# Attention and top-4 experts on one core: GpSimd's order, VectorE's first diagonal blocks, ranks from bfloat16 counts

### What does this kernel compute?

```python
def reference(x, ctx_512, L0_ffn_router_w, L0_ffn_gate_w, L0_ffn_up_w, L0_ffn_down_w):
    def _L0_xattn_ref(q, k, v):
        ...
        scores = jnp.einsum('bkgsd,bktd->bkgst', qh, kh) * scale
        attn = jax.nn.softmax(scores, axis=-1) / DROPOUT
        out = jnp.einsum('bkgst,bktd->bkgsd', attn, vh)
        return out.transpose(0, 3, 1, 2, 4).reshape(b, s, E)

    def _L0_ffn_ref(hidden_states, router_w, gate_w, up_w, down_w):
        ...
        logits = x @ router_w.T
        probs = jax.nn.softmax(logits.astype(jnp.float32), axis=-1)
        rw, sel = jax.lax.top_k(probs, TOP_K)
        rw = rw / jnp.sum(rw, axis=-1, keepdims=True)

        def body(acc, expert):
            gw, uw, dw, e = expert
            w_tok = jnp.sum(jnp.where(sel == e, rw, 0.0), axis=-1)
            h = jax.nn.silu(x @ gw.T) * (x @ uw.T)
            y = h @ dw.T
            return (acc + w_tok[:, None] * y, None)
        ...
    x = x + _L0_xattn_ref(_layernorm(x, axis=-1), ctx_512, ctx_512)
    x = x + _L0_ffn_ref(_layernorm(x, axis=-1), L0_ffn_router_w, L0_ffn_gate_w, L0_ffn_up_w, L0_ffn_down_w)
    return x
```

### Which lines change?

GpSimd makes the first variance before it waits for the constants, the second one turn later, and those of turns 0 and 3 behind the low keys, the first scatter and the addition; the row names are written one turn earlier, at the end of a turn, the last two together. In the opening VectorE does its first layer norm around the constants, and writes the diagonal blocks of sequence 0 itself from the parts of the keys, in place of four transfers; the low keys of sequence 0 have a semaphore of their own. The rank adds counts of all rows before it (bfloat16, kept by VectorE, times a matrix of ones) in place of the float32 histogram row. Of the last four loads of results two are issued by ScalarE.

```diff
@@ -175,6 +175,9 @@
         rt = sb("rt", [P, CH, E])
         identr = sb("identr", [P, P], F32R)
         reached = sb("reached", [P, P], BF16)
+        every = sb("every", [P, P], BF16)
+        regions = sb("regions", [P, E], BF16)
+        sofar = sb("sofar", [P, TOP_K, E], BF16)
         x2 = sb("x2", [P, B, H])
         ctx = sb("ctx", [P, B, KVH * D])
         vals = sb("vals", [P, UNROLL, KVH, VC])
@@ -211,7 +214,7 @@
         hot = sb("hot", [P, 2, TOP_K, E], BF16)
         at = sb("at", [P, TOP_K, E])
         pos = sb("pos", [P, UNROLL, TOP_K], U32)
-        hist = sb("hist", [1, B + 1, E])
+        hist = sb("hist", [1, B, E])
 
         krest = krows[:, :, :, :].rearrange("p b q t -> p (b q t)")[:, RING * ROW:RING * ROW + 3 * B * E]
         taken, reach, left = (krest[:, m * B * E:(m + 1) * B * E].rearrange("p (b e) -> p b e", e=E) for m in range(3))
@@ -266,6 +269,7 @@
         blank_in = [sem(f"blank_in{r}") for r in range(UNROLL)]
         zeroed_v, zeroed_p = sem("zeroed_v"), sem("zeroed_p")
         krows_v = Steps(sem("krows_v"), "high low rows")
+        first_low = sem("first_low")
         kdiag_in = [sem(f"kdiag_in{r}") for r in range(UNROLL)]
         norm1_v = Steps(sem("norm1_v"), "stats0 stats1 stats2 stats3 aggr0 aggr1 aggr2 aggr3 ve sq corr rstd shift")
         seed1_p = sem("seed1_p")
@@ -285,7 +289,7 @@
         xnt_done, xnt_copied, logits_done = sem("xnt_done"), sem("xnt_copied"), sem("logits_done")
         choose_v = Steps(sem("choose_v"), "top idx hot")
         tops_kept = sem("tops_kept")
-        rank_done = sem("rank_done")
+        rank_done, counted = sem("rank_done"), sem("counted")
         hist_kept = sem("hist_kept")
         place_v = Steps(sem("place_v"), "at pos")
         scattered = [sem(f"scattered{r}") for r in range(UNROLL)]
@@ -308,7 +312,7 @@
         waited = sem("waited")
 
         block = stack.enter_context(nc.Block())
-        zero, one, end = Idx(0, 0), Idx(0, 1), Idx(0, B - 1)
+        zero, end = Idx(0, 0), Idx(0, B - 1)
 
         def attention(eng, turn):
 
@@ -398,8 +402,6 @@
             load_query_rows(Idx(0, 1))
             sp.dma_start(ctx[:, :, :], ctx_rows.rearrange("b t c -> t b c")).then_inc(ctx_in, 16)
             load_keys(1)
-            sp.wait_ge(zeroed_v, 1)
-            diagonal(Idx(0, 0))
             load_query_rows(Idx(0, 2))
             load_x(2)
             diagonal(Idx(0, 1))
@@ -472,7 +474,7 @@
                         sp.wait_ge(y_out[t.slot], t.turns(16, 16))
                         alone(sp)
                 if b.k == B - 1:
-                    for k in range(TOP_K):
+                    for k in range(TOP_K // 2):
                         sp.dma_start(res[:, b.slot, k, :], res_v[b.k, :, k * H:(k + 1) * H]).then_inc(last_in[k], 16)
                     return
                 sp.dma_start(res[:, b.slot, :, :].rearrange("p k h -> p (k h)"),
@@ -583,10 +585,14 @@
                 pe.wait_ge(choose_v.sem, choose_v.at("hot", b))
                 if live(b.plus(-1)):
                     pe.wait_ge(hist_kept, b.times(1))
+                    pe.wait_ge(counted, b.times(1))
+                else:
+                    pe.wait_ge(zeroed_v, 8)
                 for k in range(TOP_K):
                     nc.tensor.matmul(rank_ps, reached[:, :], hot[:, b.k % 2, k, :], start=k == 0, stop=False)
-                nc.tensor.matmul(rank_ps, ones[0:1, :], hist[0:1, b.one(), :].rearrange("p o e -> p (o e)"),
-                                 start=False, stop=True).then_inc(rank_done, 1)
+                for k in range(TOP_K):
+                    nc.tensor.matmul(rank_ps, every[:, :], sofar[:, k, :], start=False, stop=False)
+                nc.tensor.matmul(rank_ps, every[:, :], regions[:, :], start=False, stop=True).then_inc(rank_done, 1)
 
             def keep_busy(n, to):
 
@@ -621,7 +627,7 @@
                             pe.wait_ge(max_taken, KVH * B)
                         keep_busy(BUSY_AT[(b.k, u)], max_ps[0])
 
-            pe.wait_ge(zeroed_v, 5)
+            pe.wait_ge(zeroed_v, 4)
             keep_busy(BUSY_FIRST, pv_ps)
             pe.wait_ge(const_in, 16)
             pe.wait_ge(router_in, 16)
@@ -630,7 +636,7 @@
 
             pe.wait_ge(hist_kept, B)
             pe.wait_ge(sums_copied, NQ * B)
-            nc.tensor.matmul(ps[:, 6, :], ones[0:1, :], hist[0:1, 1:B + 1, :].rearrange("p b e -> p (b e)"),
+            nc.tensor.matmul(ps[:, 6, :], ones[0:1, :], hist[0:1, :, :].rearrange("p b e -> p (b e)"),
                              start=True, stop=True).then_inc(hist_t, 1)
             keep_busy(BUSY_EXPERTS, max_ps[0])
 
@@ -719,10 +725,21 @@
 
             def join_parts(c):
 
-                raw = chunk_keys(c)
+                done = 0 if c else NQ * S
+                raw = chunk_keys(c)[:, done:]
                 dve.wait_ge(krows_v.sem, krows_v.at("low", Idx(0, c)))
-                nc.vector.scalar_tensor_tensor(raw.bitcast(F32R), khigh[:, :].bitcast(F32), cst[:, C_SPLIT:C_SPLIT + 1], raw,
+                nc.vector.scalar_tensor_tensor(raw.bitcast(F32R), khigh[:, done:].bitcast(F32), cst[:, C_SPLIT:C_SPLIT + 1], raw,
                                                ALU.mult, ALU.add).then_inc(krows_v.sem, 1)
+
+            def first_diagonal():
+
+                dve.wait_ge(first_low, 1)
+                dve.wait_ge(zeroed_v, 1)
+                for j in range(QUAD):
+                    rows = slice(32 * j, 32 * j + 32)
+                    high = khigh[rows, 0:NQ * S].bitcast(F32).rearrange("p (q t) -> p q t", q=NQ)
+                    nc.vector.scalar_tensor_tensor(kdiag[rows, 0, :, j, :], high, cst[rows, C_SPLIT:C_SPLIT + 1], krows[rows, 0, :, :],
+                                                   ALU.mult, ALU.add).then_inc(kdiag_in[0], 16)
 
             def norm1(c, name):
 
@@ -838,7 +855,7 @@
                     w("idx")
                     if live(b.plus(-2)):
                         alone(dve)
-                        dve.wait_ge(place_v.sem, place_v.at("at", b.plus(-2)))
+                        dve.wait_ge(counted, b.times(1, -1))
                     sel = topidx[:, b.k % 2, 0:TOP_K].unsqueeze(2).broadcast_to([P, TOP_K, E])
                     nc.vector.tensor_tensor(hot[:, b.k % 2, :, :], sel, iota.unsqueeze(1).broadcast_to([P, TOP_K, E]),
                                             ALU.is_equal).then_inc(inc, 1)
@@ -862,6 +879,14 @@
                     dve.wait_ge(place_v.sem, place_v.at("at", b))
                     with nc.allow_low_precision(reason="one term isn't zero, and it is a whole number"):
                         nc.vector.reduce_sum(pos[:, b.slot, :], at[:, :, :], AX).then_inc(place_v.sem, 1)
+
+            def count(b):
+
+                dve.wait_ge(rank_done, b.times(1, 1))
+                if live(b.plus(-1)):
+                    alone(dve)
+                    dve.wait_ge(counted, b.times(1))
+                nc.vector.tensor_tensor(sofar[:, :, :], sofar[:, :, :], hot[:, b.k % 2, :, :], ALU.add).then_inc(counted, 1)
 
             def turn(b):
 
@@ -889,6 +914,7 @@
                         do(places, b3, "at")
                     if u == 2:
                         do(places, b3, "pos")
+                        do(count, b3)
                     if u == 4:
                         do(reciprocals, b1, 1)
                         do(divide, b1, 1)
@@ -903,15 +929,19 @@
                         do(choose, b2, "hot")
 
             high_keys(0)
+            for name in norm1_v.names[:-4]:
+                norm1(0, name)
             dve.wait_ge(const_in, 16)
             nc.vector.tensor_copy(identr[:, :], ident).then_inc(zeroed_v, 1)
+            for name in norm1_v.names[-4:]:
+                norm1(0, name)
+            first_diagonal()
+            join_parts(0)
             nc.vector.tensor_copy(reached[:, :], cst[:, C_REACHED:C_REACHED + P]).then_inc(zeroed_v, 1)
-            nc.vector.tensor_copy(hist[0:1, 0, :], cst[0:1, C_START:C_START + E]).then_inc(zeroed_v, 1)
-            dve.wait_ge(zeroed_v, 6)
-            for name in norm1_v.names:
-                if name == "sq":
-                    join_parts(0)
-                norm1(0, name)
+            nc.vector.memset(every[:, :], 1.0).then_inc(zeroed_v, 1)
+            nc.vector.memset(sofar[:, :, :], 0.0).then_inc(zeroed_v, 1)
+            nc.vector.tensor_copy(regions[:, :], cst[:, C_START:C_START + E]).then_inc(zeroed_v, 1)
+            dve.wait_ge(zeroed_v, 8)
             for name in norm1_v.names[:-4]:
                 norm1(1, name)
             attention(dve, turn)
@@ -1140,7 +1170,7 @@
             def keep_counts(b):
 
                 act.wait_ge(place_v.sem, place_v.at("at", b))
-                nc.scalar.copy(hist[0:1, b.plus(1).one(), :].rearrange("p o e -> p (o e)"), rank_ps[0:1, :]).then_inc(hist_kept, 1)
+                nc.scalar.copy(hist[0:1, b.one(), :].rearrange("p o e -> p (o e)"), rank_ps[0:1, :]).then_inc(hist_kept, 1)
 
             def turn(b):
                 for u in range(KVH):
```

(33 more changed lines are left out.)

### Where does the old version spend its time?

One profiled execution on the slowest core, in us unless ns is written; L12 is line 12 of the kernel. 1 busy time (PEld: TensorE's weight loads), 2 busy tenths in 40 slices (PEclk: granted clock), 3 DMA queues, 4 the chain that ended last, 5 costly groups with the idle time before them and its releaser, 6 DMA issues.

```text
span 365.3 us, 10044 instructions
## 1 busy us (share of the span) xinstructions
PE 320.7 (88%) x2109; PEld 247.4 (68%) x2110; DVE 272.4 (75%) x1050; ACT 261.6 (72%) x737; POOL 216.1 (59%) x269
## 2 busy tenths in 40 slices
PE   0798989699999999999988689999999988989950
PEld 0564555466666666666555578999998977979940
DVE  5679999578888888888564557776656967887874
ACT  1158888589999999998855546777777766767740
POOL 1524231756666766665676407777776666776770
PEclk9989999989999999999997889999999999999995
DMA  7769811122676699621222355656667778777643
GB/s 249 182 196 314 274 30 31 47 75 89 200 218 209 185 302 273 184 88 60 76 75 91 100 152 151 200 179 190 198 208 261 232 250 260 250 233 226 206 141 120
DMA packets 46214, 63.97 MB, mean 175 GB/s; under 512 B 9683, under 2 KB 36702, under 8 KB 46176
## 3 DMA queue, kind: packets, MB, share of 16 engines
q1 hardware_dynamic: 38544, 46.47, 43.2%
q0 software_dynamic: 7632, 17.07, 13.4%
HBM read 37.93 MB, written 27.53 MB: 179 GB/s over the span
## 4 chain that ended last, share of the span: by engine, by line
PE 63%; issue 12%; DVE 8%; POOL 8%; DMA 6%; ACT 2%; POOLq 1%; SPq 0%; DVEq 0%; ACTq 0%
PE ps L666 14%; PE ps L532 8%; PE ps L555 6%; PE ps L542 6%; PE ps L660 5%; PE ps L507 4%; POOL slots L1251 4%; PE ps L687 3%; PE ps L564 3%; PE ps L684 3%; PE ps L672 3%; PE ps L685 3%; DMA results<-probs,dest 2%; DMA cst<-const 2%; DVE qrow L771 2%
## 5 line engine op out<-in xcount | busy, mean ns | idle before, releaser
L1300 POOL DMA_INDIRECT results<-probs,dest x95 | 100.6, 1059 | 49.7 <-issue 26.2
L771 DVE TENSOR_REDUCE qrow<-ps 128x4 fp32r<-128x512 f32 x128 | 87.1, 685 | 17.9 <-PE ps L532 17.1
L1251 POOL DMA_INDIRECT slots<-slotrow,pos x64 | 64.7, 1011 | 36.5 <-issue 21.5
L1102 ACT ACTIVATE probs<-ps 128x512 f32<-128x512 f32 x128 | 74.8, 598 | 9.8 <-PE ps L542 8.7
L666 PE MATMUL ps<-guw,probs 128*128 (+1 forms) x380 | 78.1, 329 | 0.0
L532 PE MATMUL ps<-scoring 128*128 128x512 f32 x128 | 60.7, 474 | 5.6 <-DVE qrow L771 4.8
L666 PEld LDWEIGHTS ps<-guw,probs 128*128 128x128 f32 x380 | 59.9, 191 | 0.1
L542 PE MATMUL ps<-scoring 128*128 128x512 f32 x128 | 51.7, 406 | 0.1
L532 PEld LDWEIGHTS ps<-scoring 128*128 128x128 f32 x128 | 24.6, 193 | 37.0 <-DVE qrow L771 24.8
L1018 DVE TENSOR_TENSOR probs<-probs,ps 128x96 f32<-128x96 f32 x95 | 24.1, 253 | 31.1 <-ACT probs L1183 28.2
L1189 ACT COPY probs<-ps 128x256 f32<-128x256 f32 x95 | 35.4, 373 | 13.8 <-PE ps L687 8.6
(11 more groups left out here) (119 smaller groups left out, 619.1 us busy)
## 6 DMA issues: line engine op xcount, KB each, us to landing
krows<-slots SPq DMA_DIRECT2D x95, 132.0 KB
qrow<-results SPq DMA_DIRECT2D x15, 512.0 KB, 4.1
guw<-gate_up SPq DMA_DIRECT2D x16, 384.0 KB
slots<-cst SPq DMA_DIRECT2D x4, 1056.0 KB, 9.9
dw<-down SPq DMA_DIRECT2D x8, 384.0 KB
krows<-ctx_k SPq DMA_DIRECT2D x4, 512.0 KB, 4.7
x<-x_in_dram SPq DMA_DIRECT2D x4, 512.0 KB, 5.0
xn<-x_by_group SPq DMA_DIRECT2D x16, 128.0 KB, 2.9
```

The lines of the kernel that those rows point to most:

```text
L771: nc.vector.reduce_max(qrow[:, b.slot, q, g, :, 3, 0], max_ps[u % 2].rearrange("p (j t) -> p j t", t=S), AX).then_inc(max_taken, 1)
L1102: nc.scalar.activation(probs[:, h, :], exp_ps[h % 2], ACT.Exp, scale=SCALE).then_inc(exp_taken, 1)
L1251: nc.gpsimd.indirect_dma_start(slots, bass.IndirectOffsetOnAxis(pos[:, b.slot, k:k + 1], 0), slotrow[:, b.slot, :], None).then_inc(scatter ...
L1300: nc.gpsimd.indirect_dma_start(results, bass.IndirectOffsetOnAxis(dest[:, t.slot:t.slot + 1], 0), yout[:, t.slot, :], None, bounds_check=N ...
```

### How fast was the old version?

| what | us |
|---|---|
| time, median of 3 (lowest to highest) | 365.33 (363.32 to 365.61) |
| profiled execution: its own time, its span | 367.11, 365.3 |
| TensorE busy in 0:10, 10:25 (granted clock) | 0.85 (1.00), 12.49 (0.89) |
| TensorE busy in 25:100, 100:185 (clock) | 67.92 (0.98), 84.66 (1.00) |
| TensorE busy in 60:72, 72:82 (clock) | 8.70 (1.00), 9.95 (0.83) |
| TensorE busy in 185:215, 215:350 (clock) | 24.16 (0.83), 128.80 (1.00) |
| VectorE busy in 25:100, 100:185, 185:215 | 64.02, 68.58, 15.93 |
| GpSimd busy in 25:100, 100:185, 185:215 | 34.90, 56.88, 15.19 |
| rank at 57.6 us: four bfloat16 products, float32 pair | 0.27, 0.40 |
| last results: four issues from 357.44, four sums from 359.76 | 1.75, 2.25 |

### What happened to the run time?

Change in run time: -2.4%.

| | before | changed |
|---|---|---|
| median, us (lowest to highest) | 365.47 (363.32 to 367.58) | 357.70 (356.59 to 359.05) |
| profiled execution: its own time, its span | 367.11, 365.3 | 359.05, 357.2 |

The ratio is 0.9755, with an interval of 0.9713 to 0.9797. The kernel became faster by 2.0 to 2.9%.

The account below looks back on a forecast made before the run. Most attention turns were taken as TensorE-bound, with gains at four edges: opening, turn 0, turn 3, drain. Terms 2 + 1 + 1 + 2.8 + 0.7 + 2 + 0.2 = 9.7 us, 9 kept: 356.3 us, range 352.5 to 361.

Parts of the forecast that it names:

- Step 1: Opening: with variances first and the second seed late, transposes follow the warm-up, about 2 us, perhaps 1 us more from the clock.
- the term of 1 us: Opening: perhaps 1 us more, since the granted clock need not fall after the idle time.
- Step 2: Turn 0: with low keys first, the key addition no longer waits for a low part queued behind a variance; 1 us.
- Step 3: Turn 3: addition issued first, so VectorE's wait goes, 2.8 us, plus about 0.7 us of the low clock that followed.
- the clock term: Turn 3: about 0.7 us from the low clock (0.83) that followed VectorE's wait.
- Step 4: Ranks, attention turns: nine bfloat16 products cost about the same as four and a float32 one; VectorE's added count is hidden.
- Step 5: Drain, GpSimd the chain: 0.8 us for naming rows, three times, less 0.4 us for two names moved together; 2 us.
- Step 6: End of the kernel: the two queues give 0.2 us.

### Why was the prediction right, and where its terms were off?

**The main cause.** GpSimd works its list in order, and in the kernel before pieces that waited or that nobody needed yet stood ahead of pieces that others waited for. The change reorders that list. In the opening TensorE's wait of 2.14 us for the query's low part goes, in turn 3 VectorE's wait of 2.78 us for the addition, and in the drain the gaps of about 0.9 us behind the namings, between scatters. GpSimd's timeline in the kernel before, turns 0 and 3, shows the pattern:

```profile
32.31 1.01 POOL L1223 TENSOR_TENSOR seed<-ve,neghalf 128x4 f32<-128x4 f32 x1 [7.42 <-DVE ve L745]
33.31 1.21 POOL L1217 TENSOR_SCALAR krows<-krows,cst 128x1024 f32<-128x1024 f32 x1
...
64.32 1.02 POOL L1223 TENSOR_TENSOR seed<-ve,neghalf 128x4 f32<-128x4 f32 x1 [6.79 <-DVE ve L745]
65.29 0.19 POOL L1262 COPY slotrow<-cst 128x4 f32<-128x4 f32 x1
66.56 1.22 POOL L1251 DMA_INDIRECT slots<-slotrow,pos  x1 [1.08 <-issue]
67.81 0.74 POOL L342 TENSOR_TENSOR x<-x,att 128x256 f32<-128x256 f32 x1
```

GpSimd stands for VectorE's variance, and the low keys of turn 0 and the addition of turn 3 come only behind it.

Moving only the variances of turns 0 and 3 behind the low keys, the first scatter and the addition gave a ratio of 0.9894 (0.9866 to 0.9923); the opening alone gave 0.9892 (0.9855 to 0.9930); moving only the row names gave 0.9862 (0.9798 to 0.9927); the bfloat16 ranks alone gave 1.0007 (0.9970 to 1.0045). All together gave 0.9755 (0.9713 to 0.9797), 365.47 to 357.70 us. The parts sum to 3.45% where the whole is 2.45%. The intervals alone would allow a smaller difference, but the traces show that parts overlap: with all else changed, putting the variances back cost 2.2 us by the first maximum of sequence 6, where moving them alone had won 4.5 us. I had forecast 356.3 us in a range of 352.5 to 361, a gain of 9 us; the medians differ by 7.8. The mechanisms of the attention stage and of the drain were right and their sizes a little high: by the last scatter 7.6 us were won of 9.5 forecast. That the last sum still shows 7.7 us is in part luck: of two effects in the expert stage that I had not seen, one took 0.9 us and the other gave 1.2 us.

**Step 1, the opening: transposes behind the warm-up 2 us earlier, and 1 us more from the clock.** They came 2.68 us earlier, at 15.27 us. The first maximum came 2.24 us earlier, since VectorE was then busy with the second chunk's statistics. With the opening alone 2.31 of 2.49 us were still there at the end of the attention stage. The clock did stay at 2.4 GHz where the old opening, after 2.14 us without a product, showed a mean of 0.84 between 20 and 26 us. Against that profiled execution it gave nothing: the lead was 2.24 us at the first maximum and 2.28 us at the first exponential. Against executions with a longer low stretch it is worth about 1 us: one with the old opening, at a mean of 0.64 in that window, took 1.04 us more between the same two points. Of four traces with the old opening two are of this kind, so the term of 1 us was too large on average. Whether VectorE's writing of the first diagonal blocks has a share in the 2.24 us was not tried apart from the late second variance.

**Step 2, turn 0: 1 us from the key addition.** Measured 0.75 us, by the lead before and behind it (2.28 and 3.03 us). The addition started 0.29 us earlier than the lead alone would have it, as the low keys were ready, and took 0.46 us less. It took 1.74 us beside GpSimd's low part of the query and small copy, and 1.28 us when it started at their end. It was back at 1.75 us when the variances were put back, with the copy beside it at 1.18 us and not 0.24. This is an addition with both inputs in SBUF, beside a GpSimd instruction that reads SBUF. The Trainium skill, SBUF — State Buffer, section Who interferes with whom, says that such a pair contends. By that rule, the trace agrees: beside each other the addition took 0.47 us and the copy 0.94 us longer than apart.

**Step 3, turn 3: 2.8 us from the wait, 0.7 us from the clock behind it.** With the variances alone moved the lead over the kernel before grew by 2.80 us, then by 0.78 us in the next turn, where the clock was 1.00 and not 0.63 between 72 and 76 us. That is as forecast, and none of it was lost in the turns that followed (4.50, 4.49 us). In the changed kernel the lead grew by 2.76 us and then by 0.29 us, so the clock term was too large there. I had written that the addition goes first; a scatter still goes ahead of it, but now both are ahead of the variance. GpSimd in the changed kernel, turn 3:

```profile
59.55 1.22 POOL L1292 DMA_INDIRECT slots<-slotrow,pos  x1 [4.93 <-issue]
60.98 0.74 POOL L346 TENSOR_TENSOR x<-x,att 128x256 f32<-128x256 f32 x1 [0.21 <-DVE att L804]
61.83 1.05 POOL L1264 TENSOR_TENSOR seed<-ve,neghalf 128x4 f32<-128x4 f32 x1
```

I had named the row names among the pieces ahead of the addition, but had not seen how large their share of the wait was: moved alone, they cut it from 2.78 to 1.7 us. A gap of 1.08 us stood between the naming and the scatter there, as in the drain, where I had read such a gap of 0.92 us.

**Step 4, the ranks: nothing.** Right: 102.17 against 102.13 us for eleven turns with the ranks alone. With all parts of the change these turns took 101.85 us; why 0.3 us less is open.

**Step 5, the drain: 2 us.** Measured 1.26 us from the last exponential to the last scatter (20.81 to 19.55), and 1.64 us with the names alone. This term was mis-sized for the profiled execution, but less than it seems. With the variances put back the same way took 19.23 us, and with eight more products of the warm-up 18.81, a gain of 2.00 us. Nearly all of the difference lies in single scatters that took 1.2 to 1.7 us where 0.96 is usual. Ahead of the last scatter's start they added 0.51 us in the kernel before, 1.00 in the changed one, and 0.74 and 0.28 in the other two. Without them the gain is 1.75 to 1.81 us in all three. What makes a scatter long is open.

**Step 6, the end: 0.2 us from two queues.** This term was not there. From the last scatter of results to the last sum there are 6.79 us in the changed kernel and 7.04 and 7.03 in two others with two queues, and 6.43 to 7.31 us in the five with one queue. The Trainium skill, DMA: Bandwidth & Descriptors, section Issuing engines are not separate DMA queues, says that loads from several queues run on the same 16 engines, and that only issue time is saved. By that rule, the trace agrees: the issues took 0.80 and 0.87 us side by side where four in a row took 1.75 us, and the sums came no earlier.

**What the sum left out.** Two things came in the expert stage, which the change doesn't touch. In the changed kernel's profiled execution the clock was low over the first pages (0.59 between 202 and 210 us), and 0.93 us of the lead went. An execution of nearly the same kernel, with the variances put back, had the clock at 1.00 there and took 6.59 and not 7.85 us for the first four pages. Eight more products between the stages gave 1.00 there too, but the time stayed as it was (ratio 0.9759 against 0.9755), as the products held the first page for about 1 us. And between pages 56 and 60 the lead grew by 1.22 us. All four kernels with the bfloat16 ranks took 6.06 to 6.33 us there, the four without them 7.32 to 7.46 us. VectorE waits there for an earlier scatter of results, 1.6 us in the kernel before and 0.8 us in the changed one. Why the ranks' code should change that is open; it was not tried, and with the ranks alone the time is as before.

### What carries over to other kernels?

On an engine that works in order, read each long wait for what stands behind it in the list: if a later piece is ready and someone waits for it, swap the two. The engine may be idle for 40% of the span and still hold up the others, as GpSimd did here (busy 59% before and 60% after). Price such parts one at a time with the traces: a gap read in one place, as that behind a row's naming, is found in others too, and parts that cut the same wait don't add up. A few products more to keep the clock up are not free if they can run past the arrival of the data.

### What was not expected of the hardware?

- A wait of VectorE in turn 3 cost more than its length. After the wait of 2.78 us TensorE's clock fell to a mean of 0.63 (72 to 76 us), and without it there were another 0.78 us to win. The clock fell between 66 and 80 us in all three traces with this wait, and in none of the three without a wait there. With a wait of 1.7 us in turn 3 the clock fell in one execution (0.51 in the same window) and stayed at 1.00 between 66 and 80 us in another.
- The same code meets the low clock at other times in each execution. With an unchanged opening the mean from 20 to 26 us was 0.84 in one trace and 0.64 in another. From 185 to 215 us it was 0.83 in the traces of all eight kernels, but the low part fell in different places: the mean was 0.59 between 202 and 210 us in one, and 1.00 in another with equal warm-up, and the way from the last scatter to the fifth page's gate was 15.88 and 13.38 us. One profile is then not enough for a difference of 2 us: the spans of these two kernels are 357.2 and 357.3 us, their ratios to the kernel before 0.9755 and 0.9812.
